# One-head attention by tiles with key differences and three rounded products; third maxima read ahead of the other work

### Which function is being tuned?

```python
# first block, one head of 128
kp = ctx @ Wk.T;  vp = ctx @ Wv.T + bv;  qp = layernorm(x) @ Wq.T + bq
probs = softmax(qp @ kp.T / sqrt(128))          # 1024 x 6404
x = x + (probs @ vp) @ Wo.T + bo
...
# third block, 16 heads of 64
scores = einsum('bqhd,bkhd->bhqk', q * SCALE, k)
attn = softmax(scores, axis=-1)
out = einsum('bhqk,bkhd->bqhd', attn, v)
```

### What was edited?

In `attention_one_head` the score banks take the shift once, and every tile adds its key difference (three fp32r products for each half of the queries). Keys and values are projected for four tiles at a time. Each half has two Exps on ScalarE, one that writes the rounded probabilities and one the full ones; VectorE subtracts them, and the weighted sum is three fp32r products for each half instead of one in fp32. The denominators are split between VectorE and GpSimd. The loop is unrolled. In `many_heads` ScalarE reads the third entry ahead of its second Exp, and VectorE reads the third entry and the maxima of the last keys ahead of its second sum.

```diff
+            def project(c):
...
+                for j, (w, x) in enumerate(((wk_hi, g.dc_hi), (wk_hi, g.dc_lo), (wk_lo, g.dc_hi))):
+                    last = pe.matmul(aux[:, c % 2, 0, 0:width], w[:, :], x[:, at:at + width], start=(j == 0), stop=(j == 2))
                 last.then_inc(kv_psum, 1)
...
+            def scores(t, h):
...
+                if t > 0:
+                    pe.wait_ge(p_ready, 2 * t - 1 + h)
...
+                for k_part, q_part in ((k_hi, g.q_hi), (k_hi, g.q_lo), (k_lo, g.q_hi)):
+                    last = pe.matmul(s_banks[:, half(h)], k_part[:, c % 2, col:col + P], q_part[:, half(h)],
+                                     start=False, stop=False, skip_group_check=True)
+                last.then_inc(s_ready, 1)
+
+            def weighted(t):
...
+                parts = ((v_hi, p_hi, PRING), (v_lo, p_hi, PRING), (v_hi, p_lo, 2))
+                for j, (v_part, p_part, ring) in enumerate(parts):
+                    if j == 2:
+                        pe.wait_ge(lo_ready, 2 * t + 2)
                     for h in range(HALVES):
...
+            for t in range(TILES + 1):
+                if t < TILES:
+                    for h in range(HALVES):
+                        scores(t + 1, h)
+                if t % 4 == 1 and t // 4 < CHUNKS:
+                    project(t // 4 + 1)
+                weighted(t)
...
+            def exp(t, h):
...
+                act.activation(p_hi[0:m, t % PRING, half(h)], s_banks[0:m, half(h)], ACT.Exp, scale=scale)
...
+                act.activation(p_full[0:m, t % 2, half(h)], s_banks[0:m, half(h)], ACT.Exp, scale=scale).then_inc(p_ready, 1)
...
+            for t in range(TILES + 1):
+                low_probs(t)
+                gather(t)
+                if t % 4 == 1 and t // 4 < CHUNKS:
+                    low_parts(t // 4 + 1)
...
@@ -1460,7 +1501,7 @@
                             exp(p + 1, h)
                         if h == 0:
                             keep_rise(p + 1, second)
-                    keep_rise(p + 1, third)
+                            keep_rise(p + 1, third)
...
@@ -1548,14 +1589,14 @@
                     larger(p + 1, second)
+                    larger(p + 1, third)
+                    work = side_work(p, t)
+                    if work is not None and work[0] == "tail":
+                        reduce_last(p + 1, work[2])
                     gather(p, 2 * t + 1)
                     if t == 4 * CHUNKS and p + 1 < PAIRS:
                         shift_by(p + 1)
-                    larger(p + 1, third)
-                    work = side_work(p, t)
                     if work is not None:
-                        if work[0] == "tail":
-                            reduce_last(p + 1, work[2])
```

More of the change, by code:

```diff
@@ L40 @@
 V_STAGE = 5
+PRING = 3
 V_EARLY = 18
@@ L282, in attention_one_head @@
     with ExitStack() as ctx:
[L283 to L286, removed]
+        wk_hi, wk_lo = core.sb("wk0T_hi", [P, P], F32R, ctx), core.sb("wk0T_lo", [P, P], F32R, ctx)
+        k_hi, k_lo = core.sb("k_hi0", [P, 2, BANK], F32R, ctx), core.sb("k_lo0", [P, 2, BANK], F32R, ctx)
+        v_hi, v_lo = core.sb("v_hi0", [P, 2, BANK], F32R, ctx), core.sb("v_lo0", [P, 2, BANK], F32R, ctx)
+        p_hi, p_lo = core.sb("p_hi0", [P, PRING, NQ], F32R, ctx), core.sb("p_lo0", [P, 2, NQ], F32R, ctx)
+        p_full = core.sb("p_full0", [P, 2, NQ], ctx=ctx)
         den = core.sb("den0", [P, NQ], ctx=ctx)
@@ L289, in attention_one_head @@
         bv_wide, bias = core.sb("bv_wide0", [P, P], ctx=ctx), core.sb("bias0", [P, P], ctx=ctx)
-        s_banks = core.psum("s_banks0", [P, 2, NQ], ctx)
+        s_banks = core.psum("s_banks0", [P, NQ], ctx)
         o_banks = core.psum("o_banks0", [P, NQ], ctx)
-        aux = core.psum("aux0", [P, 2, BANK], ctx)
-        staged, kv_psum = core.sem("staged0"), core.sem("kv_psum0")
-        k_hi_ready, k_lo_ready, v_ready = core.sem("k_hi_ready0"), core.sem("k_lo_ready0"), core.sem("v_ready0")
@@ L295, in attention_one_head @@
[L295 to L298, removed]
-        block = ctx.enter_context(nc.Block())
+        aux = core.psum("aux0", [P, 2, 2, BANK], ctx)
+        names = ("w_rounded0", "w_split0", "kv_psum0", "k_hi_ready0", "k_lo_ready0", "v_hi_ready0", "v_lo_ready0", "s_ready0",
+                 "p_ready0", "lo_ready0", "pv_done0", "den_done0", "den_pool0", "den_psum0", "bv_ready0", "bias_psum0", "o_ready0",
+                 "out_psum0", "chained_b")
@@ new lines, in attention_one_head, with keys_of, half, value_tiles @@
+        (w_rounded, w_split, kv_psum, k_hi_ready, k_lo_ready, v_hi_ready, v_lo_ready, s_ready, p_ready, lo_ready, pv_done,
+         den_done, den_pool, den_psum, bv_ready, bias_psum, o_ready, out_psum, chained) = (core.sem(n) for n in names)
+        block = ctx.enter_context(nc.Block())
+        def keys_of(t):
+            return P if t < TILES else TAIL
+        def half(h):
+            return slice(h * BANK, (h + 1) * BANK)
+        def value_tiles(c):
+            return range(4 * c, min(4 * c + 4, TILES + 1))
@@ L301, in _ @@
         @block.gpsimd
         def _(pool):
[L303 to L313, removed]
@@ L314, in _ @@
-            pool.wait_ge(kv_psum, 2 * BODIES)
-            copy(2 * BODIES + 1, 1, TAIL)
+            for t in range(TILES + 1):
+                m = keys_of(t)
+                pool.wait_ge(p_ready, 2 * t + 2)
+                if t == 0:
+                    pool.tensor_copy(den[:, SPLIT:NQ], p_full[:, 0, SPLIT:NQ]).then_inc(den_pool, 1)
+                else:
+                    pool.wait_ge(den_pool, t)
+                    pool.tensor_tensor(den[0:m, SPLIT:NQ], den[0:m, SPLIT:NQ], p_full[0:m, t % 2, SPLIT:NQ], ALU.add)\
+                        .then_inc(den_pool, 1)
@@ L317, in _ @@
         @block.tensor
         def _(pe):
[L319 to L326, removed]
-                last.then_inc(kv_psum, 1)
@@ L329, in scores @@
[L329 to L336, removed]
-                    for h in range(HALVES):
-                        last = pe.matmul(s_banks[:, i % 2, h * BANK:(h + 1) * BANK], k_part,
-                                         q_part[:, h * BANK:(h + 1) * BANK], start=(j == 0), stop=(j == 3))
-                last.then_inc(s_ready, 1)
@@ L342, in weighted @@
[L342 to L349, removed]
+            def project(c):
+                width = chunk_width(c)
+                if c >= 2:
+                    pe.wait_ge(k_lo_ready, c - 1)
+                    pe.wait_ge(v_lo_ready, c - 1)
+                at = c * BANK
+                for j, (w, x) in enumerate(((wk_hi, g.dc_hi), (wk_hi, g.dc_lo), (wk_lo, g.dc_hi))):
+                    last = pe.matmul(aux[:, c % 2, 0, 0:width], w[:, :], x[:, at:at + width], start=(j == 0), stop=(j == 2))
+                last.then_inc(kv_psum, 1)
+                for t in value_tiles(c):
+                    i, m = t % 4, keys_of(t)
+                    last = pe.matmul(aux[0:m, c % 2, 1, i * P:(i + 1) * P], g.ctxT[:, t * P:t * P + m], g.wvT[:, :],
+                                     start=True, stop=True)
+                last.then_inc(kv_psum, 1)
@@ new lines, in scores @@
+            def scores(t, h):
+                c, col = t // 4, (t % 4) * P
+                if t > 0:
+                    pe.wait_ge(p_ready, 2 * t - 1 + h)
+                if t % 4 == 0:
+                    pe.wait_ge(k_lo_ready, c + 1)
+                if t == 0:
+                    pe.matmul(s_banks[:, half(h)], g.one_row[:, :], g.shift[:, half(h)], start=True, stop=False,
+                              skip_group_check=True)
+                for k_part, q_part in ((k_hi, g.q_hi), (k_hi, g.q_lo), (k_lo, g.q_hi)):
+                    last = pe.matmul(s_banks[:, half(h)], k_part[:, c % 2, col:col + P], q_part[:, half(h)],
+                                     start=False, stop=False, skip_group_check=True)
+                last.then_inc(s_ready, 1)
@@ new lines, in weighted @@
+            def weighted(t):
+                c, col, m = t // 4, (t % 4) * P, keys_of(t)
+                pe.wait_ge(p_ready, 2 * t + 2)
+                if t % 4 == 0:
+                    pe.wait_ge(v_lo_ready, c + 1)
+                parts = ((v_hi, p_hi, PRING), (v_lo, p_hi, PRING), (v_hi, p_lo, 2))
+                for j, (v_part, p_part, ring) in enumerate(parts):
+                    if j == 2:
+                        pe.wait_ge(lo_ready, 2 * t + 2)
+                    for h in range(HALVES):
+                        last = pe.matmul(o_banks[:, half(h)], v_part[0:m, c % 2, col:col + P],
+                                         p_part[0:m, t % ring, half(h)], start=(t == 0 and j == 0),
+                                         stop=(t == TILES and j == 2), skip_group_check=True)
@@ L350, in weighted @@
                 last.then_inc(pv_done, 1)
             pe.wait_ge(g.later_in, 16 * len(g.later_loads))
+            pe.wait_ge(w_split, 1)
+            project(0)
             for h in range(HALVES):
[L354 to L370, removed]
```

(96 more changed lines are left out.)

### What does the profiler show before the change?

The page is one execution under the profiler, slowest core; times in us unless marked ns, Lnnn a source line. Parts: engine busy times, 40 slices in busy tenths (PEclk is TensorE's granted clock), DMA queues, the critical chain, the costliest instruction groups (busy, mean ns, idle before and its releaser), DMA issues. The chain is left out here.

```text
span 2500.0 us, 37953 instructions
## 1 busy us (share of the span) xinstructions
PE 2361.2 (94%) x12596; PEld 1238.0 (50%) x12596; DVE 1762.4 (70%) x3064; ACT 1508.7 (60%) x2061; POOL 1058.9 (42%) x925
## 2 busy tenths in 40 slices
PE   5899899998999999999999999999999999999996
PEld 3566587334444444444444444444444444444444
DVE  7533432676878887878878787877887878776663
ACT  0233333665777677677767776776677667765551
POOL 5100001002545544544554455545544545547880
PEclk8899899998999999999999999999999999999998
DMA  1000012451000000000000000000000000000002
GB/s 67 1 0 0 27 44 73 182 192 36 18 14 12 18 22 18 12 26 14 14 16 22 18 12 18 22 14 16 14 26 14 15 15 22 17 16 22 21 8 84
DMA packets 81745, 74.91 MB, mean 30 GB/s; under 512 B 4856, under 2 KB 65048, under 8 KB 81184
## 3 DMA queue, kind: packets, MB, share of 16 engines
q1 hardware_dynamic: 81568, 72.67, 8.8%
HBM read 41.71 MB, written 30.95 MB: 29 GB/s over the span
## 5 line engine op out<-in xcount | busy, mean ns | idle before, releaser
L1244 POOL TENSOR_TENSOR den<-den,p_ring 128x416 f32<-128x416 f32 (+1 forms) x800 | 972.8, 1219 | 842.8 <-ACT p_ring L1405 842.8
L1405 ACT ACTIVATE p_ring<-banks_d 128x1024 f32<-128x1024 f32 (+1 forms) x816 | 827.9, 1023 | 140.1 <-PE banks_d L1265 111.4
L1513 DVE TENSOR_TENSOR den<-den,p_ring 128x608 f32<-128x608 f32 (+1 forms) x800 | 855.1, 1074 | 40.4 <-ACT p_ring L1405 36.2
L1279 PE MATMUL banks_d<-p_ring,v 128*64 128x512 f32 (+1 forms) x3264 | 827.9, 610 | 0.0
L1489 DVE CUSTOM_DVE_ANT_0 rise<-banks_d,rise 128x512 f32<-128x512 f32 x672 | 462.6, 688 | 255.9 <-PE banks_d L1302 255.2
L1415 ACT ACTIVATE rise<-banks_d 128x512 f32<-128x512 f32 x672 | 401.5, 597 | 258.3 <-PE banks_d L1302 258.3
L1265 PE MATMUL banks_d<-q,kk 64*128 64x512 f32 x3264 | 539.2, 403 | 0.0
L1265 PEld LDWEIGHTS banks_d<-q,kk 64*128 64x128 f32 x3264 | 309.2, 185 | 91.0 <-ACT p_ring L1405 28.4
L1279 PEld LDWEIGHTS banks_d<-p_ring,v 128*64 128x64 f32 (+1 forms) x3264 | 183.1, 135 | 323.6 <-issue 239.7
L1302 PE MATMUL banks_d<-ahead,q 64*128 64x512 f32 x1344 | 307.8, 441 | 29.4 <-DVE maxbuf L1489 21.5
L1265 PE MATMUL banks_d<-q,kl 64*128 64x512 f32 x1632 | 332.8, 392 | 0.0
(11 more groups left out here) (230 smaller groups left out, 1929.2 us busy)
## 6 DMA issues: line engine op xcount, KB each, us to landing
v_scratch<-v_stage SPq DMA_DIRECT2D x100, 256.0 KB, 2.0
v<-v_scratch SPq DMA_DIRECT2D x96, 256.0 KB
o_scratch<-o_raw SPq DMA_DIRECT2D x8, 512.0 KB, 4.0
o_all<-o_scratch SPq DMA_DIRECT2D x8, 512.0 KB, 7.4
up<-in_c_fc SPq DMA_DIRECT2D x8, 256.0 KB, 2.7
down<-in_c_proj SPq DMA_DIRECT2D x8, 256.0 KB, 3.0
ctxT<-in_ctxT SPq DMA_DIRECT2D x1, 1602.0 KB, 11.3
ctxT<-in_ctxT SPq DMA_DIRECT2D x1, 1600.0 KB, 7.8
```

The lines of the kernel that those rows point to most:

```text
L1244: pool.tensor_tensor(acc, acc, new, ALU.add).then_inc(den_pool, 1)
L1279: last = pe.matmul(o_banks[rows, h, :], v[0:keys, ci % VRING, t % 4, rows], p_ring[0:keys, G % RING, head * BANK:(head + 1) * BANK], start ...
L1405: act.activation(p_ring[0:keys, G % RING, :].rearrange("p (b n) -> p b n", b=2), s_banks[0:keys, 2 * h:2 * h + 2, :], ACT.Exp, scale=scale ...
L1513: dve.tensor_tensor(acc, acc, new, ALU.add).then_inc(den_vector, 1)
```

### How long did it take before?

| what | value |
|---|---|
| median of three runs | 2502.83 us |
| the profiled execution, its span | 2501.78 us, 2500.0 us |
| granted TensorE clock, mean | 0.977 |
| busy share PE, DVE, ACT, POOL | 94%, 70%, 60%, 42% |
| 120 to 240 us (one-head attention): PE, DVE, ACT busy of 120 | 120.00, 43.14, 49.24 us |
| 1000 to 1250 us (many heads): PE, DVE, ACT, POOL busy of 250 | 242.82, 201.01, 177.54, 126.08 us |
| many heads, DVE sum of 608 columns (L1513), POOL sum of 416 (L1244) | 1074 ns, 1219 ns mean |
| one-head attention, DVE sum of 1024 columns (L426) | 1226 ns mean |

### What did the forecast say?

TensorE was taken to bound both stages. From 2503 us, 38 us for one-head attention and 27 us for many heads were taken off, giving 2438 us, range 2420 to 2462.

### What happened to the run time?

The edit saved 3.0% of the run time.

The changed kernel takes 2426.93 us (median of four runs, 2425.93 to 2428.38) against 2501.7 us before: the ratio is 0.9701, with a 95% interval of 0.9685 to 0.9718. That is 74.8 us, or 3.0%, faster. The forecast was 2438 us.

The account below looks back on a forecast made before the run.

Parts of the forecast that it names:

- One-head attention: One-head stage: a TensorE tile falls from 4.01 us to 3.26, so 51 tiles save about 0.75 us each, 38 us.
- The room of VectorE there: One-head stage: VectorE needs 2.61 us a tile, with each subtraction at half of 1226 ns, and stays below TensorE.
- The waits in many heads: Many heads: TensorE waits behind VectorE's sums, 21.5 + 18.3 us; read first, the banks come free before TensorE asks.
- A third of that given back: Many heads: later next read and held second Exp take back a third of the gain, leaving 27 us.
- the forecast 27 us: Many heads: the saving expected from reading first, after a third of the 21.5 + 18.3 us is given back.
- The first half of the step: Many heads: the sum put behind VectorE's early read pushes the next tile's read later; no separate size given.
- The second half: Many heads: ScalarE holds its second Exp until the third entry is there, counted as a loss; no separate size.
- The way to a slower kernel: One-head stage: VectorE and GpSimd stretch each other, 4.3 us a tile, many heads gains nothing: about 2518 us; slower 0.04.

### Why was the prediction right, and where it was wrong?

The direction and the size held: 2426.9 us was measured, 2438 forecast, with a range of 2420 to 2462. Two separate causes made the kernel 74.8 us faster. With the new one-head attention alone it took 2461.1 us, 42.0 less than the kernel before, which took 2503.1 us beside that run and 2501.7 beside the changed kernel; the reads placed first in the many-heads stage brought the other 34.2.

- **One-head attention, forecast 38 us.** The step was that TensorE sets the pace and that a tile falls from 4.01 us to at most 3.26, since twelve fp32r products replace eight of them and an fp32 weighted sum of 1.69 us. This was right. A tile took 3.12 us: a product costs 0.227 us, not 0.235, and the projections 0.40 us a tile, not 0.44. By these terms 0.52 of the 0.89 us saved in a tile are the scores (eight products before, six after, for the shift is no longer added in every tile), 0.33 the weighted sum and 0.04 the projections; no run took them apart. Over the whole loop the Exps of two tiles stand 3.97 us apart before and 3.10 after, which is 43.6 us in 50 steps. The first Exp starts at the same time in both traces (94.6 and 94.7 us), and from the last tile's Exp to the output copy the changed kernel takes 1.1 us longer, which leaves the 42.5 us seen at the end of the loop.
- **The room of VectorE there, forecast as 2.61 us a tile.** This term was mis-sized. Its subtraction of 512 columns was put at half of a 1024-column sum, 613 ns. Without GpSimd's part of the denominators it took 686, and with it 902 on average: 0.67 to 0.70 us for 77 of 102 subtractions, and 1.57 to 1.59 for the 25 that had all or most of one of GpSimd's sums beside them. VectorE was busy for 112.2 of 120 us, 2.9 us a tile, so the forecast room of 0.65 us under TensorE was 0.2. It cost nothing here only because TensorE had as much to do: with two of TensorE's products taken away, 0.45 us a tile, the loop ended only 4.4 us sooner and the kernel took 2426.6 us.
- **The split between VectorE and GpSimd.** Undone, the kernel took 2427.6 us: no difference. The split takes 416 columns off VectorE's sum, which saves it 0.21 us a tile, and costs it 0.46 us in the two subtractions. The Trainium skill's page "SBUF — State Buffer", under "Who interferes with whom", says that a VectorE instruction with two inputs in SBUF contends with a GpSimd instruction that reads SBUF. The trace agrees: subtractions with both inputs in SBUF went from 686 to 902 ns on average, while those with one input in PSUM took 692 ns with and without GpSimd's sums.
- **The waits in many heads, forecast 21.5 + 18.3 us.** Right: with the reads first, 1.1 us of such waits are left, and with them in their old places, behind VectorE's sums, 21.0 + 18.3 us are back. In the first seven pairs the tiles up to the 48th became 39.9 us shorter in sum.
- **A third of that given back, because the sum put behind the read pushes the next read later and ScalarE holds its second Exp.** The give-back was put at 13 us and came to about 6 (39.9 us gained in the tiles, 34.1 in the stage), most of it for another reason, so that the forecast 27 us came as near as they did is in part luck. The first half of the step is seen and is small: the sum that now stands behind VectorE's early read runs beside GpSimd's, takes 1.27 us, and pushes VectorE's next read 0.19 us behind ScalarE's. With ScalarE's read put back late this sum is short, and the tiles in question are 6.7 us shorter in sum. The second half had the wrong sign: the held Exp was a gain. It lets GpSimd's sum start 0.97 us after VectorE's instead of before it, so VectorE's sum just ahead takes 0.79 us and not 1.26, and the read behind that one is on time. With ScalarE's read alone put back behind the Exp the kernel took 2436.4 us, 9.5 more, though nothing waited for that read. The traces show 6.1 us of this in the many-heads stage, 12.3 lost in 84 tiles and the 6.7 won back among them; the rest is open. What the stage gave back lay at the seven pair changes: 7.8 us, in which TensorE waits for the next pair's keys behind VectorE's shift products.
- **The way to a slower kernel**, VectorE and GpSimd stretching each other until the weighted sum waits in series, was real in its mechanism and not in its price: the stretch came (902 ns on average), but from 120 to 240 us the last products of a tile never waited while TensorE had its twelve products. The 4.3 us a tile that it was priced at is not worked out in the forecast, and 608 of 1024 columns at 1226 ns are 728 ns, not 726.

Taking the new wait at the pair changes away did not pay. With those keys subtracted ahead of the sum the wait was gone, and the kernel took 2425.1 and 2424.6 us in two tries, where 2420 was expected. In the profiled execution of each, TensorE's mean clock was 0.86 or lower over 12 us behind six and five of the seven pair changes; the changed kernel showed this behind two. Over the eight profiled executions the clock fell behind one or two pair changes in the four where TensorE waits at all seven, and behind three to six in the four where it waits at one or none. That the clock takes back what the wait had cost is what these executions show; whether it must is open.

### What carries over to other kernels?

Price the engine that is next in line with the neighbours that will run beside it, not with its time alone: here VectorE's room was 0.2 us a tile and not 0.65, and moving work to GpSimd freed none. A mean can hide two kinds of an instruction: look at the longest as well. When a buffer's reads are moved ahead, look at what the displaced instructions now run beside; 6 us of 34 in the traces (9.5 by the measured times) came from an Exp that was held back and so kept two sums apart at the place where it counted. A wait that ends in the trace is not yet time: look for it again in the granted clock.

### What did the runs show of the hardware?

- Beside a sum of 416 columns on GpSimd, a VectorE instruction with both inputs in SBUF ran either at its own time or about 0.9 us longer in the one-head stage: of the 102 subtractions of 512 columns 77 took 0.67 to 0.70 us and 25 took 1.57 to 1.59, of the 50 sums of 608 columns 37 took 0.77 to 0.79 us and 13 took 1.67 to 1.68. The longer ones had 1.03 us of a GpSimd sum beside them on average. With GpSimd idle, all 102 subtractions took 0.67 to 0.70 us. In many heads a sum of 608 columns took 0.79 us alone, and 1.26 to 1.65 in the places shown beside GpSimd's sum.
- TensorE's clock fell to 0.50 of 2.4 GHz, the level of 1.2 GHz, also where it had not waited: about 1.7 us lost at a time, in stretches of 12 us that show it busy for all 12.00.
- A delay of TensorE can hide from its own idle time: with ScalarE's read late, the many-heads stage took 6.1 us longer from its first weighted sum on (1820.2 us against 1814.1, at the same clock), and TensorE's busy time for the same 10217 products rose by 5.7 of them (1796.2 us against 1790.5). The delay stood as idle time of the weight loads instead (0.25 us at a place). The Trainium skill's page "Perfetto Trace Analysis", under "Identifying the Most-Contended Engine", says that TensorE's matmul busy share is not a good measure of how close a kernel is to its roofline, because pipelined products look smaller in the trace. The trace agrees that the busy share is a poor gauge, though here the same products looked longer, not smaller.
